# A cross-attention and mixture-of-experts kernel: most of the dense expert computed inside the attention loop, routed rows added to the output by indirect DMAs

### What is the reference?

```python
x = x + _L0_xattn_ref(ctx_2048, _layernorm(x, axis=-1), L0_xattn_b, itok_Bx1_68_817)
x = x + _L0_ffn_ref(_layernorm(x, axis=-1), ...)
...
# _L0_xattn_ref: 16 heads, dh = 16
logits = jnp.einsum('bhqd,bhkd->bhqk', Q, Kh) + b        # then masked by seq_len
weights = jax.nn.softmax(logits, axis=-1)
out = jnp.einsum('bhqk,bhkd->bhqd', weights, Vh)
...
# _L0_ffn_ref: D_MODEL = 256, HIDDEN = 512, N_EXPERTS = 8, TOP_K = 2
shared = jnp.einsum('bth,hd->btd', jax.nn.silu(jnp.einsum('btd,dh->bth', x, sw1)) * jnp.einsum('btd,dh->bth', x, sw2), sw3)
probs = jax.nn.softmax(jnp.einsum('btd,de->bte', x, rw) + rb, axis=-1)
w, idx = jax.lax.top_k(probs, TOP_K)
w = w / jnp.sum(w, axis=-1, keepdims=True)
h = jax.nn.silu(jnp.einsum('btd,edh->beth', x, ew1)) * jnp.einsum('btd,edh->beth', x, ew2)
eout = jnp.einsum('beth,ehd->betd', h, ew3)
return shared + routed                                    # routed: the two experts' rows by their gates
```

### What does the change do?

The dense expert of batches 0 to 27 moves into the attention iterations (256 tokens each, of the batch two iterations back), using a new PSUM bank taken from the attention output `pv`; the last four batches remain as two shared tiles of the expert phase. SiLU is made there of a tanh on ACT and two DVE operations. Attention writes residual plus dense expert to the output. Scattered rows carry two more columns, the gate and the token's number; the expert phase scales its result by the gate when it leaves PSUM, and GpSimd adds each 128 rows to the output by an indirect DMA with addition. The expert phase has 45 tiles, and no gathers and no combining.

```diff
+        self.EARLY = self.B - self.HEAD * self.TILE // self.S
...
+                for kind, of in enumerate((self.row[:], self.logits[:, self.tiles(m), :])):
+                    count(v.scalar_tensor_tensor(self.sel[:, c, kind], self.rank[:, self.tiles(m), :], float(c), of,
+                                                 ALU.is_equal, ALU.mult))
+            done(29)
+            count(v.tensor_reduce(self.slot_f[:].rearrange("p c n k -> p (c n k)"),
+                                  self.sel[:].rearrange("p c n k e -> p (c n k) e"), AX.X, ALU.add))
+            done(30)
+            count(v.tensor_copy(self.slot_idx[:, :, self.tiles(m)], self.slot_f[:, :, 0, :]))
+            wait_for(dve, self.exp_ready, m)
+            count(v.tensor_tensor(self.diff[:], self.slot_f[:, 1, 1, :], self.slot_f[:, 0, 1, :], ALU.subtract))
...
+    def exponent(self, act, m):
+        act.wait_ge(self.step, self.STEPS * (m + 1))
+        wait_for(act, self.gate_part, 3 * m)
+        self.nc.scalar.activation(self.ex[:], self.diff[:], ACT.Exp).then_inc(self.exp_ready, 1)
+
+    def load_stage(self, sp, p, rows):
+        for c in range(2):
+            sp.dma_start(self.stages[:, p, c], rows).then_inc(self.stage_ld[p], 16)
...
+        if p == 0:
+            hold(pool, self.passed, self.exp_ready, i + 1)
+            g.tensor_scalar(self.total[:], self.ex[:], 1.0, None, ALU.add).then_inc(self.gate_part, 1)
+            hold(pool, self.passed, self.gate_part, 3 * i + 1)
+            g.tensor_tensor(self.gates[:, 0], self.total[:], self.minus_one[:], ALU.pow).then_inc(self.gate_part, 1)
+            hold(pool, self.passed, self.gate_part, 3 * i + 2)
+            g.tensor_tensor(self.gates[:, 1], self.ex[:], self.gates[:, 0], ALU.mult).then_inc(self.gate_part, 1)
+            hold(pool, self.passed, self.gate_part, 3 * i + 3)
+        hold(pool, self.passed, self.stage_ld[p], 32 * (i + 1))
+        g.tensor_copy(self.stages[:, p, :, :, self.sh.D], self.gates[:, :, J * p:J * p + J]).then_inc(self.gate_in, 1)
         hold(pool, self.passed, self.idx_ready, 2 * i + p + 1)
+        hold(pool, self.passed, self.gate_in, 2 * i + p + 1)
         for c in range(2):
             for j in range(J):
                 g.indirect_dma_start(xn_rows, bass.IndirectOffsetOnAxis(ap=self.idx[p][:, c, j:j + 1], axis=0),
-                                     self.stages[:, p, j, :], None).then_inc(self.scattered[p], 16)
-
-
-def attention_phase(nc, sh, rt, x, ctx, itok, att_b, rw, rb, x2_dram, xn_dram, slots_dram, ident, first_rows, first_w, first_split):
+                                     self.stages[:, p, c, j, :], None).then_inc(self.scattered[p], 16)
...
+        pv = st.enter_context(nc.psum_tensor("pv", [P, 2, S], F32))
+        ff = st.enter_context(nc.psum_tensor("ff", [P, 2, S], F32))
...
+                if fin:
+                    sp.wait_ge(base_done, base_is)
+                    sp.dma_start(rows_of(out, done3), x2[1 - p][:]).then_inc(base_st, 16)
...
+                def split_h(hc):
+                    if ffn:
+                        f = b - 2
+                        hold(pool, passed_pool, fh_done, HC * f + hc + 1)
+                        if hc == 0:
+                            hold(pool, passed_pool, fy_done, J * f)
+                        g.tensor_copy(fh_hi[:, hc, :], fh[hc % 2][:]).then_inc(fh_hi_ready, 1)
+                        hold(pool, passed_pool, fh_hi_ready, HC * f + hc + 1)
+                        g.tensor_tensor(fh_lo[:, hc, :], fh[hc % 2][:], fh_hi[:, hc, :].bitcast(F32), ALU.subtract)\
+                            .then_inc(fh_lo_ready, 1)
...
+                if feed:
+                    hold(pool, passed_pool, xnT_ready, b)
+                    if not isinstance(b, int) or b > 1:
+                        hold(pool, passed_pool, fup_done, HC * (b - 1))
+                    g.tensor_copy(fx_hi[:], xnT[:]).then_inc(fx_hi_ready, 1)
+                    hold(pool, passed_pool, fx_hi_ready, b)
+                    g.tensor_tensor(fx_lo[:], xnT[:], fx_hi[:].bitcast(F32), ALU.subtract).then_inc(fx_lo_ready, 1)
...
+                def gated_unit(hc):
+                    if ffn:
+                        at = HC * (b - 2) + hc + 1
+                        dve.wait_ge(ft_ready, at)
+                        v.scalar_tensor_tensor(ft[:], ft[:], 1.0, ff[:, 0, :], ALU.add, ALU.mult).then_inc(fu_ready, 1)
+                        wait_for(dve, fh_lo_ready, at - 2)
+                        dve.wait_ge(fu_ready, at)
+                        v.tensor_tensor(fh[hc % 2][:], ft[:], ff[:, 1, :], ALU.mult).then_inc(fh_done, 1)
+
+                if fin:
+                    dve.wait_ge(fy_done, J * (b - 2))
+                    v.scalar_tensor_tensor(x2[1 - p][:], ff[:], 0.5, x2[1 - p][:], ALU.mult, ALU.add).then_inc(base_done, 1)
...
+                    if ffn and s in (1, 2, 4, 5):
+                        act.wait_ge(fup_done, HC * (b - 2) + (1, 2, 4, 5).index(s) + 1)
+                        a.activation(ft[:], ff[:, 0, :], ACT.Tanh, scale=0.5).then_inc(ft_ready, 1)
...
-                    wait_for(pe, oT_ready, 2 * (b - 1) + g // 2 + 1)
+                    wait_for(pe, oT_ready, 2 * b + g // 2)
                 for kt in range(J):
                     for r in range(R):
                         h, u, c0 = R * g + r, 2 * g + r // 2, (r % 2 * J + kt) * S
-                        last = t.matmul(pv[OW * r:OW * (r + 1), g, :], v_cols[p][:, kt, h, :], prob[:, u % 4, c0:c0 + S],
+                        last = t.matmul(pv[OW * r:OW * (r + 1), g % 2, :], v_cols[p][:, kt, h, :], prob[:, u % 4, c0:c0 + S],
                                         start=(kt == 0), stop=(kt == J - 1))
                 last.then_inc(pv_done, 1)
 
+            def ff_up(f, hc):
+                if hc == 0:
+                    pe.wait_ge(fx_lo_ready, f + 1)
+                    wait_for(pe, base_done, f)
+                else:
+                    pe.wait_ge(fh_done, HC * f + hc)
+                for n in range(2):
+                    k = 0
+                    for c in range(2):
+                        at = n * W_PART + c * sh.HID + hc * P
+                        for a, x_part in ((w_hi, fx_hi), (w_lo, fx_hi), (w_hi, fx_lo)):
+                            last = t.matmul(ff[:, n, :], a[:, at:at + P], x_part[:, c, :], start=(k == 0), stop=(k == 5))
+                            k += 1
+                last.then_inc(fup_done, 1)
+
+            def ff_down(f, j):
+                if j == 0:
+                    pe.wait_ge(fh_done, HC * f + HC)
+                m = 0
+                for hc in range(HC):
+                    if j == 0:
+                        pe.wait_ge(fh_lo_ready, HC * f + hc + 1)
+                    at = 2 * W_PART + hc * sh.D
+                    for a, b in ((fh_hi, w_hi), (fh_hi, w_lo), (fh_lo, w_hi)):
+                        last = t.matmul(ff[:, j, :], a[:, hc, j * P:j * P + P], b[:, at:at + sh.D],
+                                        start=(m == 0), stop=(m == 3 * HC - 1))
+                        m += 1
+                last.then_inc(fy_done, 1)
...
-                step(0, after=[turns0])
-                step(1, after=[turns1])
+                def up(hc):
+                    return [lambda: ff_up(b - 2, hc)] if ffn else []
+
+                def down(j):
+                    return [lambda: ff_down(b - 2, j)] if ffn else []
+
+                step(0, after=[turns0] + up(0))
+                step(1, after=[turns1] + up(1))
                 step(2, [turn_o], [turns2])
-                step(3, [], [turns3])
-                step(4, [turns4])
+                step(3, [], [turns3] + up(2))
+                step(4, [turns4], up(3))
                 step(5, [turns5])
-                step(6, [turn_xn], [router, turns6])
-                step(7, after=[turns7])
+                step(6, [turn_xn], down(0) + [router, turns6])
+                step(7, after=[turns7] + down(1))
...
-    N = sh.SHARED + ROUTED
+    N = HEAD + ROUTED
...
-            def store_routed(n, p, w):
-                row, is_ready = sp.snap(entry(n, ROW, sh.TAIL0 - w)), sp.snap(2 * n + 2)
-                sp.wait_ge(y_ready, is_ready)
-                sp.dma_start(rows_of(slots_dram, row, w), y_out[p][:, 0:w // P, :]).then_inc(y_st[p], 16)
...
-            def gather_rows(idx, buf):
-                for c in range(2):
-                    for n in range(GROUP):
-                        g.indirect_dma_start(picked[c][buf][:, n, :], None, slots_dram[0:sh.SPARE0, :],
-                                             bass.IndirectOffsetOnAxis(ap=idx[:, c, n:n + 1], axis=0))\
-                            .then_inc(gathered[buf], 16)
...
+            def meta(i, p, w):
+
+                c = w // P
+                hold(pool, passed, rows_ld[p], 16 * i + 16)
+                g.tensor_copy(gate_of[p][:, 0:c], rows[p][:, 0:c, D]).then_inc(meta_ready, 1)
+                g.tensor_copy(idx[p][:, 0:c], rows[p][:, 0:c, TOKEN]).then_inc(meta_ready, 1)
+
```

(165 more changed lines are left out.)

343 lines of the change are left out of this document (135 added, 208 removed).

### Where does the old version spend its time?

How to read it: one execution, slowest core, us unless ns; L and a number is a source line. 1 busy time by engine, 2 the same in 40 slices (tenths; PEclk the granted TensorE clock), 3 DMA queues, 4 the chain that set the end, 5 groups by cost and what they waited for, 6 DMA issues and landing times.

```text
span 1795.0 us, 38496 instructions
## 1 busy us (share of the span) xinstructions
PE 1646.6 (92%) x12020; PEld 1333.4 (74%) x12020; DVE 1287.5 (72%) x2890; ACT 1003.8 (56%) x1787; POOL 584.9 (33%) x867
## 2 busy tenths in 40 slices
PE   5999989999999999847999999999998888999998
PEld 4666656666666666636889898888888888878987
DVE  6889898889888888936555556565556666566666
ACT  3766666666666666723555555555555556433332
POOL 4335554445555445424000000000001221576453
PEclk9999898888888888968999999999999999999999
DMA  5234333333333333416444444444435546577665
GB/s 194 89 112 131 120 126 118 119 126 121 108 128 117 117 120 121 145 65 214 158 154 152 140 160 132 165 137 166 142 133 183 175 165 204 159 231 246 195 206 176
DMA packets 200952, 267.71 MB, mean 149 GB/s; under 512 B 13628, under 2 KB 154940, under 8 KB 200892
## 3 DMA queue, kind: packets, MB, share of 16 engines
q1 hardware_dynamic: 180684, 225.51, 38.0%
q0 software_dynamic: 12288, 33.57, 5.5%
q10 hardware_dynamic: 7920, 7.87, 1.3%
HBM read 175.93 MB, written 90.96 MB: 149 GB/s over the span
## 4 chain that ended last, share of the span: by engine, by line
PE 44%; issue 4%; POOL 2%; DVE 2%; ACT 2%; DMA 2%; SPq 0%; ACTq 0%; DVEq 0%; POOLq 0%
PE y L1319 15%; PE gate L1298 13%; PE up L1298 13%; PE tp_e L1281 2%; POOL picked L1226 2%; ACT w_hi L1370 1%; DVE res L1467 1%; DVE h_full L1489 1%; DMA w_raw<-in_L_ffn_ew 1%; POOL slot_rows L261 1%; DMA slot_rows<-stages,idx_s 0%; ACT h_hi L1394 0%; DVE h_lo L1493 0%; DMA stages<-xn_rows 0%; DMA slot_rows<-y_out 0%
## 5 line engine op out<-in xcount | busy, mean ns | idle before, releaser
L564 DVE TENSOR_REDUCE negm<-s_ps 128x2 f32<-128x512 f32 x512 | 328.3, 682 | 47.2 <-PE s_ps L795 45.1
L733 ACT ACTIVATE prob<-st_ps 128x512 f32<-128x512 f32 x512 | 283.4, 617 | 24.5 <-PE st_ps L807 22.4
L1212 POOL TENSOR_TENSOR w_lo<-w_raw,w_hi 128x1024 fp32r<-128x1024 f32 x15 | 35.5, 2366 | 657.2 <-ACT w_hi L1370 657.2
L1319 PE MATMUL y<-w_hi,h_hi 128*128 128x256 f32 x824 | 239.0, 290 | 7.7 <-DVE h_lo L1493 7.7
L1493 DVE TENSOR_TENSOR h_lo<-h_full,h_hi 128x512 fp32r<-128x512 f32 (+1 forms) x236 | 178.1, 755 | 90.1 <-ACT h_hi L1394 90.1
L1394 ACT CAST h_hi<-h_full 128x512 fp32r<-128x512 f32 (+1 forms) x236 | 133.7, 566 | 188.9 <-DVE h_full L1489 188.9
L1319 PE MATMUL y<-w_lo,h_hi 128*128 128x256 f32 x824 | 238.2, 289 | 0.0
L1319 PE MATMUL y<-w_hi,h_lo 128*128 128x256 f32 x824 | 237.7, 289 | 0.0
L795 PE MATMUL s_ps<-k_rows,q_rows 64*128 64x256 f32 x1024 | 179.3, 357 | 53.2 <-DVE negm L564 49.7
L1388 ACT ACTIVATE act_g<-gate 128x512 f32<-128x512 f32 (+1 forms) x236 | 128.2, 543 | 173.6 <-PE up L1298 173.6
L795 PEld LDWEIGHTS s_ps<-k_rows,q_rows 64*128 64x128 f32 x1024 | 106.4, 202 | 150.6 <-DVE negm L564 80.3
(11 more groups left out here) (193 smaller groups left out, 3531.4 us busy)
## 6 DMA issues: line engine op xcount, KB each, us to landing
w_raw<-in_L_ffn_ew SPq DMA_DIRECT2D x129, 512.0 KB, 4.5
slot_rows<-zeros SPq DMA_DIRECT2D x43, 512.0 KB, 3.1
c_in<-in_ctx SPq DMA_DIRECT2D x32, 512.0 KB, 3.3
rows<-slot_rows SPq DMA_DIRECT2D x28, 512.0 KB, 3.8
slot_rows<-y_out SPq DMA_DIRECT2D x28, 512.0 KB, 2.9
x_in<-in_x SPq DMA_DIRECT2D x32, 256.0 KB, 2.7
x_res<-in_x SPq DMA_DIRECT2D x32, 256.0 KB, 2.9
x_rows<-x SPq DMA_DIRECT2D x32, 256.0 KB, 3.2
```

The costliest lines, as they stand in the source:

```text
L564: v.tensor_reduce(negm[:, j, mine], s_ps[:, a * HALF:(a + 1) * HALF].rearrange("p (h s) -> p h s", h=2), AX.X, ALU.max, negate=True).then_ ...
L733: a.activation(prob[:, s % 4, cols], st_ps[:, cols], ACT.Exp).then_inc(exp_done, 1)
L1319: last = t.matmul(y[:, k, c * D:(c + 1) * D], a[:, hc, tok:tok + P], b[:, at:at + D], start=(m == 0), stop=(m == 3 * HC - 1))
```

### How fast was the old version?

| | before |
|---|---|
| median of 3 runs | 1797.79 us (1793.17 to 1798.72) |
| profiled execution | 1796.85 us, span 1795.0 us |
| mean granted PE clock | 0.936 of full speed |
| PE busy | 1646.6 us (92%), 12020 matmuls |
| DVE busy | 1287.5 us (72%) |
| ACT busy | 1003.8 us (56%) |
| GpSimd (POOL) busy | 584.9 us (33%) |
| DMA | 267.71 MB, mean 149 GB/s |

### Faster or slower?

New time over old: 1.0715, so slower.

The kernel got slower: 1922.5 us (1917.4 to 1938.7) against 1797.8 us, a ratio of 1.0715 (95% interval 1.0647 to 1.0782). 1766 us was predicted, with 1700 to 1832 us as the range.

A forecast was written before the change was run, and what follows sets the result against it. PE was taken to bound attention and the expert tiles. 28 x 8.1 = 227 us added, 256 us removed and some 3 us saved at the end made 32 us less: 1766 us, range 1700 to 1832 us.

The forecast's parts named there:

- attention stays bound by PE, at 32 us a batch: Attention: PE at 22.1 + 9.3 = 31.4 us a batch stays above DVE; 32 us taken, 227 us added over 28 batches.
- PE's waits filled: Attention: PE's wait for the maxima, 21.0 us in 300 or 1.7 us a batch, is filled by the added matmuls.
- the regained clock: Attention: a denser PE gets back some of its granted clock, 0.88 before, as where it is fully busy at 1.00.
- The 72 matmuls of the dense expert: Attention: 72 added matmuls of 256 columns in each of 28 batches, 0.129 us each, 9.3 us a batch.
- DVE's 25 us a batch: Attention: nine more DVE operations add about 3.9 us to its 21.1 us a batch, about 25 us, below PE's.
- The indirect additions: Routed tiles: additions should fit beside an idle GpSimd; gathers, combining and row stores vanish off PE's path; tiles stay PE-bound.
- new waits and the smaller attention output: Attention: waits in the chain matmul, tanh, two DVE steps, matmul, and the smaller output; batch taken as 32 us, not 31.4.
- 14 shared tiles of 18.3 us removed: Shared tiles at the end: 104 matmuls and 18.3 us each on PE; removing 14 is worth 256 us.
- The prediction's way to the other side: Attention: clock stays 0.88, the ACT, DVE and GpSimd chain stalls PE; 35 us a batch, about 1850 us; chance of slower 0.25.

### Why was the prediction wrong?

**The main cause is one place in GpSimd's instruction order.** The change put two of the dense expert's four high-low splits of each batch behind an instruction that waits 5.9 us for VectorE, so TensorE stood 2.6 us a batch at the down projection, and in the batch followed row by row its granted clock then fell to half for nearly 7 us. With only those two splits moved ahead of that instruction the kernel took 1763.3 us instead of 1922.5, which is 1.8% faster than before the change (ratio 0.9822, interval 0.9797 to 0.9847); the attention phase fell by 154 us. The slowdown against the old kernel is 125 us, so this alone turns its sign. That 1763.3 us lies so close to the forecast 1766 is luck: attention is then 183 us longer than before the change and not 227, and the rest 213 us shorter and not 259, and the two errors cancel.

- *The prediction held that attention stays bound by PE, at 32 us a batch, with PE's waits filled and some clock regained: this step failed.* A batch took 35.3 to 36.3 us. The old wait did shrink (for the maxima, 21.0 to 4.2 us in 300), but 22.1 us of a new one, for GpSimd, came in, and the clock stayed at 0.89. The prediction added up busy times of PE and DVE. It did not follow GpSimd, which now stood between DVE's product and PE's matmul and was only half busy; its order, not its load, made the wait. With the splits moved, a batch took 30.5 us at a clock of 0.99, so the regained clock that was forecast exists, and it is what the wait had withheld.
- *What the clock makes of a wait.* Without the wait PE's idle time fell by 2.3 us a batch, and the same 268 matmuls took 3.5 us less. PE's rows of one batch have the order: 2.4 us of waits with little work around them, then 0.50 of full speed, then 1.00 again. The Trainium skill agrees, in TensorE: Matmul & The Clock Gate, section "What's actually happening": "the default state is throttled, and activity releases the throttle."
- *The 72 matmuls of the dense expert were priced at 9.3 us of PE a batch.* The sum held up: 22.1 us busy before and 9.3 make 31.4, and 31.8 us were measured at nearly the same clock. DVE's 25 us a batch held too: 25.5 us were measured (393.2 us of 560 with 15.4 batches). At 0.99 all 268 matmuls took 28.4 us.
- *The indirect additions were to fit beside a GpSimd that was idle in the routed tiles: this failed in the half tiles (256 slots).* It held in the full tiles (512 slots), where PE is busy for 200 of 200 us. In the half tiles a round on GpSimd (two additions, their landing, the low part of a weight, two copies) takes 15.3 us where a tile took 11.9 before, and the loads of the next weights are issued behind it. 13 rounds took 194.5 us where they took 154.3, and these 40 us are most of the 42 us by which the part after attention missed its forecast. With the weight's low part made before the wait for the landing, a half tile took 12.8 us and this part of the kernel 21.9 us less; with plain stores in place of additions, 13.1 us and 29 us less. A reason to keep the wait: the Trainium skill says in DMA: Bandwidth & Descriptors, section "Rules for kernel authors", that an accumulating DMA reads its destination and writes it later with nothing holding the bytes in between, and to wait for the earlier DMA's semaphore. No run here shows a lost addition.
- *For new waits and the smaller attention output the prediction allowed 0.6 us a batch, and for the staging, the gates and the wider rows nothing.* With the dense work taken out, attention still took 45 us longer than before, 1.4 us for each of 32 batches. Some 9 us of that went with the old size of the attention's output in PSUM, which is hardly more than the runs differ by; the other 36 us go with a lower granted clock (0.85 against 0.89), and their origin was not found.
- *14 shared tiles of 18.3 us removed.* Right in size: 256 us forecast, and 217 measured with the half tiles' loss of about 40 in it.
- *The prediction's way to the other side*, a chain through ACT, DVE and GpSimd that stalls PE while the clock stays at 0.88, was priced at 35 us a batch and 1850 us; slower had a chance of 1 in 4. Attention came out that way in its batch and its clock, but what stalled PE was not the length of that chain: the same operations in another order on GpSimd took 30.5 us. The half tiles came on top.

The sum: 110 us too little added for attention (337 against 227) and 42 too much taken off for the rest (217 against 259), on the predicted 1766, give 1918 us, and the profiled execution took 1917.4.

### What carries over to other kernels?

When work is moved onto the path of the bounding engine, follow its chain through every engine, and on each look at what stands ahead of it in that engine's own order: a half-idle engine that waits for something unrelated is as late as a full one. Price a wait of TensorE at more than its length if the clock falls after it; here 2.3 us of idle time cost another 3.5. Additions to memory that must wait for one another make a round on the issuing engine; add it up for the shortest tile, keep other work between issue and wait, and keep the next large load from starting with them.

### What did the hardware show beyond that?

- Adding DMAs hold the DMA engines far longer than plain stores of the same rows: for about 9 MB in 300 us, 9792 packets and 26.5% of the engines' time, against 3310 packets and 8.3%. One of 128 rows kept GpSimd busy for 1.57 us on average against 0.96 us, and landed in a median of 3.8 against 2.4 us in the full tiles.
- The same addition landed after 8.3 us where it started together with 1.5 MB of weights, and after 3.9 us where another order on GpSimd kept them apart; the weights' own landing (512 KB each) went from 6.9 to 5.6 us.
- More work for PE can come with a higher clock: without the dense matmuls attention ran at 0.82 (0.89 before the change, also without them), with them and the late splits at 0.88, and with them and the splits in time at 0.99 (200 to 760 us). The dense work then adds only about 5 us a batch (949.2 - 810.6 us over 28), about half of its 9.3 us.
